# A state-space and LoRA feed-forward kernel with another prologue, another first head, and the skip term added to the taps

### What is the reference?

```python
mask = arange(L) < length[:, None]
u_m = x * mask[:, None, :]
dtA = (-exp(log_A_real) + 1j * A_imag) * exp(log_dt)[:, None]
K = 2 * real(einsum('hn,hnl->hl', C * (exp(dtA) - 1) / A, exp(dtA[:, :, None] * arange(L))))
y = (causal_convolution(u_m, K) + u_m * D[:, None]) * mask[:, None, :]
base = y @ W_base.T + b_base
rw, sel = top_k(y @ W_router.T, 2)            # softmax over the two
lora = einsum('ter,te,eor->to', einsum('td,erd->ter', y, A), w, B) * 2.0
out = x + base + lora
```

### What does the change do?

The weight words are loaded, all eight units without waiting, into the memory of their low parts, and are turned into low parts in place, all by VectorE. The second operand of the LoRA product gets its own words. The prologue's powers are made before the coefficients, ScalarE copies the first head's table out of them, and the states of head 0 begin from those. TensorE runs 36 transposes of the identity twice in the prologue. Head 0 of the linear layer takes the products with the high weights first and those with the low weights last. The first group of four heads stands outside the loop on every engine. The skip term D is added to tap 0 in the tables, so that the taps need only a copy and a subtraction; the sum of the taps moves from the third head of a group to the second. In the last head all of segment 0 and a part of segment 1 go ahead of the turn of the LoRA operand.

The core of the diff:

```diff
         w_hi = sb("w_hi", [P, NC, COLS], F32R)
+
+        with nc.sbuf_tensor("w_words", [P, NC, COLS], F32) as w_words, nc.sbuf_tensor("b2_words", [P, O], F32) as b2_words:
+            pass
         w_lo = sb("w_lo", [P, NC, COLS], F32R)
+        b2_lo = sb("b2_lo", [P, O], F32R)
         b2_hi = sb("b2_hi", [P, O], F32R)
...
-            return slots[:, (u % RING) * COLS:(u % RING + 1) * COLS]
+            return w_words[:, u, :]
 
         def bank(name):
...
         def over_pairs(q):
             return cur[:, q, :].unsqueeze(2).broadcast_to([P, GP, NPOS])
 
-        def tables(engine, g, first=False):
+        def powers(engine, g):
+
+            if not isinstance(g, int) or g > 0:
+                engine.wait_ge(tab_stored, 64 * g)
+                engine.wait_ge(k_summed, g)
+            engine.wait_ge(sincos_ready, 3 * g + 3)
+            engine.tensor_tensor(comb[:, 1, :, 0:NPOS], decay[:], sines[:], ALU.mult).then_inc(powers_ready, 1)
+            engine.tensor_tensor(comb[:, 0, :, 0:NPOS], decay[:], cosines[:], ALU.mult).then_inc(powers_ready, 1)
+            engine.wait_ge(powers_ready, 2 * g + 2)
+
+        def tables(engine, g):
+
             done = [0]
 
             def then(ins):
                 ins.then_inc(tab_chain, 1)
                 engine.wait_ge(tab_chain, TAB_STEPS * g + done[0])
 
-            if not first:
-                engine.wait_ge(tab_stored, 64 * g)
-                engine.wait_ge(k_summed, g)
-            engine.wait_ge(sincos_ready, 3 * g + 3)
             e_re, e_im = comb[:, 0, :, 0:NPOS], comb[:, 1, :, 0:NPOS]
             f_re, f_im = comb[:, 0, :, FCOL:FCOL + NPOS], comb[:, 1, :, FCOL:FCOL + NPOS]
-            engine.tensor_tensor(e_im, decay[:], sines[:], ALU.mult)
-            then(engine.tensor_tensor(e_re, decay[:], cosines[:], ALU.mult))
             engine.tensor_tensor(term_a[:], e_re, over_pairs(2), ALU.mult)
             then(engine.tensor_tensor(term_b[:], e_im, over_pairs(3), ALU.mult))
             then(engine.tensor_tensor(f_re, term_a[:], term_b[:], ALU.subtract))
+            engine.tensor_tensor(comb[:, 0, :, FCOL], comb[:, 0, :, FCOL], cur[:, 5, :], ALU.add).then_inc(taps_ready, 1)
             engine.tensor_tensor(term_a[:], e_im, over_pairs(4), ALU.mult)
             then(engine.tensor_tensor(term_b[:], e_re, over_pairs(3), ALU.mult))
             then(engine.tensor_tensor(f_im, term_a[:], term_b[:], ALU.subtract))
             then(engine.tensor_tensor(comb[:, :, :, LAM_IM], comb[:, 1, :, P].unsqueeze(1).broadcast_to([P, 2, GP]),
                                       signs[:], ALU.mult))
             assert done[0] == TAB_STEPS
+            if isinstance(g, int) and g == 0:
+                engine.wait_ge(early_tab, 5)
             engine.tensor_tensor(comb[:, 1, :, LAM_RE], comb[:, 0, :, LAM_RE], signs[:, 0, :],
                                  ALU.mult).then_inc(comb_ready, 1)
 
...
+            load_xt(0, 0)
             sp.dma_start(len_row[:], bass.AP(lengths.tensor, 0, [[0, P], [1, B]])).then_inc(lens_in, 16)
-            load_unit(0)
-            load_unit(1)
-            load_xt(0, 0)
-            sp.dma_start(d_rows[:], skip).then_inc(d_in, 16)
-            load_unit(2)
-            load_unit(3)
...
             sp.wait_ge(zeros_ready, 1)
             sp.dma_start(bass.AP(k_dram, 0, [[2 * KROW, H], [KROW, 2], [1, P]]), zeros).then_inc(pad_stored, 16)
+            for u in range(HALF, NC):
+                load_unit(u)
             load_xt(1, 1)
-            sp.dma_start(ym[:].rearrange("p c n -> p (c n)"), b2).then_inc(b2_in, 16)
+            sp.dma_start(b2_words[:], b2).then_inc(b2_in, 16)
             sp.dma_start(bias_rows[:], bass.AP(b_base.tensor, 0, [[0, P], [1, O]])).then_inc(bias_in, 16)
+            store_k(0)
+            sp.wait_ge(pad_stored, 16)
+            sp.wait_ge(k_stored, 32)
+            load_toep(0, 0)
             store_tables(0)
-            store_k(0)
...
+            load_toep(1, 1)
             sp.wait_ge(tab_stored, 64)
             for h in range(1, UNROLL - 1):
                 load_tab(h, h)
-            sp.wait_ge(pad_stored, 16)
-            sp.wait_ge(k_stored, 32)
+            for h in range(UNROLL):
+                load_x(h, h)
             for h in range(2):
-                load_toep(h, h)
...
             decay_argument(0)
-            pool.wait_ge(comb_ready, 1)
             low_f(pool, 0, 0)
-            for u in range(DVE_UNITS, NC):
-                pool.wait_ge(wt_hi_ready, u + 1)
-                pool.tensor_tensor(w_lo[:, u, :], unit_words(u), w_hi[:, u, :].bitcast(F32),
...
                 act.activation(y_hi[:, j % 2, c, :], ym[:, c, :], ACT.Copy).then_inc(y_hi_ready, 1)
 
             act.wait_ge(const_ready, 1)
+            preload(ACT.Exp)
+            split_u(0, 0, 16)
+            weight_high(0)
+            weight_high(1)
+            group_decay(0)
             preload(ACT.Sin)
-            weight_high(0)
             group_sincos(0)
-            weight_high(1)
             act.wait_ge(half_angle, 1)
             act.activation(small[4][:, 0:HP], small[2][:, 0:HP], ACT.Sin, scale=0.5).then_inc(half_sin, 1)
             act.activation(small[5][:, 0:HP], small[3][:, 0:HP], ACT.Sin, scale=-0.5,
                            bias=half_pi[:]).then_inc(half_sin, 1)
-            preload(ACT.Exp)
-            group_decay(0)
-            split_u(0, 0, 16)
+
+            re_rows, im_rows = comb[0:N, 0, 0, :], comb[0:N, 1, 0, :]
+            act.wait_ge(powers_ready, 2)
+            act.activation(tab[0:N, 0, 0:NPOS], re_rows[:, 0:NPOS], ACT.Copy).then_inc(early_tab, 1)
+            act.activation(tab[N:P, 0, 0:P], im_rows[:, 0:P], ACT.Copy).then_inc(early_tab, 1)
+            act.activation(tab[N:P, 0, LAM_RE:LAM_RE + 1], re_rows[:, P:NPOS], ACT.Copy).then_inc(early_tab, 1)
+            act.activation(tab[0:N, 0, LAM_IM:LAM_IM + 1], im_rows[:, P:NPOS], ACT.Copy).then_inc(early_tab, 1)
+            act.activation(tab[N:P, 0, LAM_IM:LAM_IM + 1], im_rows[:, P:NPOS], ACT.Copy,
+                           scale=-1.0).then_inc(early_tab, 1)
+            split_g(0)
             weight_high(2)
-            weight_high(3)
-            act.wait_ge(comb_ready, 1)
-            for half in range(2):
-                act.activation(tab[half * N:(half + 1) * N, 0, 0:TROW - 1], comb[0:N, half, 0, 0:TROW - 1],
-                               ACT.Copy).then_inc(tab_loaded[0], 8)
-            act.wait_ge(tab_loaded[0], 16)
-            split_gf(0, 0)
-            split_u(1, 1, 16)
-            act.wait_ge(b2_in, 16)
-            act.activation(b2_hi[:], ym[:].rearrange("p c n -> p (c n)"), ACT.Copy,
-                           scale=SCALING).then_inc(b2_hi_ready, 1)
-            act.wait_ge(ksum_chain, 1)
-            act.wait_ge(pad_stored, 16)
+            act.wait_ge(early_tab, 5)
             first_state(0)
             cross_terms(0, 0, 1)
+            weight_high(3)
             cross_terms(0, 0, 2)
             split_state(0, 0)
             for c in range(3, NV):
                 cross_terms(0, 0, c)
-                weight_high(RING + c - 3)
+                if c == 4:
+                    act.wait_ge(tab_chain, TAB_STEPS - 1)
+                    for half in range(2):
+                        act.activation(tab[half * N:(half + 1) * N, 0, FCOL:FCOL + NPOS],
+                                       comb[0:N, half, 0, FCOL:FCOL + NPOS], ACT.Copy).then_inc(tab_loaded[0], 8)
+                    act.wait_ge(tab_loaded[0], 16)
+                    split_f(0)
             split_state(0, 1)
-            act.wait_ge(tab_loaded[1], 16)
-            split_gf(1, 1)
+            preload(ACT.Exp)
+            split_u(1, 1, 16)
+            for u in range(HALF, HALF + 2):
+                weight_high(u)
             split_y(0, 0, 0)
             split_y(0, 0, 1)
+            act.wait_ge(tab_loaded[1], 16)
+            split_g(1)
+            split_f(1)
+            for u in range(HALF + 2, NC):
+                weight_high(u)
+            act.wait_ge(b2_in, 16)
+            act.activation(b2_hi[:], b2_words[:], ACT.Copy, scale=SCALING).then_inc(b2_hi_ready, 1)
             early_states(1, 1)
             split_u(2, 2, 32)
             act.wait_ge(tab_loaded[2], 16)
-            split_gf(2, 2)
+            split_g(2)
+            split_f(2)
 
             def head(i, j, t=None):
                 if i_left(i, 1):
...
-                    dve.tensor_tensor(k_full[:, :, 0], k_full[:, :, 0], d_rows[:, bass.ds(GP * g, GP)],
-                                      ALU.add).then_inc(ksum_chain, 1)
-                elif n == 2:
-                    dve.wait_ge(ksum_chain, KSUM_STEPS * g + 2)
-                    dve.tensor_copy(k_split[:, 0, :, :], k_full[:]).then_inc(k_ready, 1)
-                else:
-                    dve.wait_ge(k_ready, 2 * g + 1)
-                    dve.tensor_tensor(k_split[:, 1, :, :], k_full[:], k_split[:, 0, :, :].bitcast(F32),
-                                      ALU.subtract).then_inc(k_ready, 1)
```

(260 more changed lines are left out.)

18 lines of the change are left out of this document (4 added, 14 removed).

### Where does the old version spend its time?

How to read it: one execution, slowest core, us unless ns; L and a number is a source line. 1 busy time by engine, 2 the same in 40 slices (tenths; PEclk the granted TensorE clock), 3 DMA queues, 4 the chain that set the end, 5 groups by cost and what they waited for, 6 DMA issues and landing times.

```text
span 1243.1 us, 22693 instructions
## 1 busy us (share of the span) xinstructions
PE 1185.4 (95%) x6496; PEld 1129.0 (91%) x6496; DVE 815.8 (66%) x2413; ACT 639.1 (51%) x1533; POOL 545.9 (44%) x506
## 2 busy tenths in 40 slices
PE   1599999999999999999999999999999999999998
PEld 0599999999999999999999999999999999999998
DVE  8766667566676666667576676666667576666663
ACT  5564645445464554645455464554645455463450
POOL 1563633535354353633535354353534535354331
PEclk9999999999999999999999999999999999999999
DMA  5433323424323333323423323332323423323310
GB/s 200 172 93 105 114 82 116 131 76 123 118 77 114 123 99 95 118 87 108 131 81 118 118 84 106 123 106 89 121 90 102 131 88 111 118 92 99 123 38 34
DMA packets 65714, 132.16 MB, mean 106 GB/s; under 512 B 6436, under 2 KB 39972, under 8 KB 65700
## 3 DMA queue, kind: packets, MB, share of 16 engines
q1 hardware_dynamic: 65700, 132.00, 33.3%
HBM read 89.80 MB, written 42.17 MB: 106 GB/s over the span
## 4 chain that ended last, share of the span: by engine, by line
PE 88%; DVE 6%; issue 2%; ACT 1%; POOL 1%; DMA 1%; DVEq 0%; ACTq 0%
PE ps_base L959 61%; PE ps_y L945 7%; PE ps_y L952 6%; PE ps_u L935 6%; PE ps_base L971 6%; DVE k_full L692 2%; POOL w_lo L436 1%; PE ps_h L977 1%; PE ps_h L966 1%; ACT ps_y L508 1%; DVE state L730 1%; DVE slots L776 1%; PE ps_h L927 0%; DVE state L722 0%; DVE k_split L696 0%
## 5 line engine op out<-in xcount | busy, mean ns | idle before, releaser
L959 PE MATMUL ps_base<-w_hi,y_hi 128*128 128x388 f32 (+1 forms) x1536 | 531.5, 346 | 12.8 <-DVE slots L776 12.8
L959 PE MATMUL ps_base<-w_lo,y_hi 128*128 128x388 f32 (+1 forms) x1536 | 520.9, 339 | 0.0
L959 PE MATMUL ps_base<-w_hi,y_lo 128*128 128x388 f32 (+1 forms) x1536 | 520.3, 339 | 0.0
L959 PEld LDWEIGHTS ps_base<-w_hi,y_hi 128*128 128x128 f32 x1536 | 289.2, 188 | 27.7 <-issue 23.5
L272 POOL TENSOR_TENSOR s_lo<-state,s_hi 128x512 fp32r<-128x512 f32 x127 | 165.3, 1302 | 303.9 <-ACT s_hi L513 301.6
L959 PEld LDWEIGHTS ps_base<-w_lo,y_hi 128*128 128x128 f32 x1536 | 289.2, 188 | 0.0
L959 PEld LDWEIGHTS ps_base<-w_hi,y_lo 128*128 128x128 f32 x1536 | 288.8, 188 | 0.0
L278 POOL TENSOR_TENSOR y_lo<-ym,y_hi 128x512 fp32r<-128x512 f32 x64 | 82.5, 1289 | 316.7 <-ACT y_hi L529 316.7
L507 ACT ACTIVATE ps_y<-state,tab 64x128 f32<-64x128 f32 x384 | 139.8, 364 | 136.9 <-DVE state L730 133.2
L730 DVE TENSOR_TENSOR state<-state,ps_y 128x128 f32<-128x128 f32 x384 | 110.2, 287 | 152.0 <-ACT ps_y L508 149.9
L529 ACT ACTIVATE y_hi<-ym 128x512 fp32r<-128x512 f32 x128 | 78.8, 632 | 153.4 <-DVE ym L735 153.4
(11 more groups left out here) (132 smaller groups left out, 1576.5 us busy)
## 6 DMA issues: line engine op xcount, KB each, us to landing
xt_slot<-in_xt_dram SPq DMA_DIRECT2D x64, 512.0 KB, 3.9
slots<-in_x_dram SPq DMA_DIRECT2D x64, 512.0 KB, 3.4
out_dram<-slots SPq DMA_DIRECT2D x63, 512.0 KB, 2.9
tab_dram<-comb SPq DMA_DIRECT2D x64, 129.5 KB, 2.4
toep<-k_dram SPq DMA_DIRECT2D x64, 128.0 KB, 3.2
tab<-tab_dram SPq DMA_DIRECT2D x63, 129.5 KB, 3.3
slots<-in_w_all_dram SPq DMA_DIRECT2D x8, 580.0 KB, 5.5
ym<-in_b_dram SPq DMA_DIRECT2D x1, 512.0 KB, 9.1
```

What stands on the lines that cost most here:

```text
L959: mm = pe.matmul(ps_base[s][:, 0:SEG[s + 1] - SEG[s]], y[:, j % 2, c, :], w[:, c, SEG[s]:SEG[s + 1]], start=(c == 0 and n == 0), stop=(c = ...
```

### How long did it take before?

| what | before |
| --- | --- |
| time, median of 3 runs | 1244.97 us (1244.8 to 1245.41) |
| profiled execution: its time, its span | 1245.25 us, 1243.1 us |
| granted TensorE clock, mean of the span | 1.00 |
| PE busy | 1185.4 us (95%) |
| DVE busy | 815.8 us (66%) |
| ACT busy | 639.1 us (51%) |
| POOL busy | 545.9 us (44%) |
| PE busy in 0 to 50 us of the span | 10.37 us |
| one matmul of the linear layer (L959) | 339 to 346 ns |
| the two crossed products of a state step (L507, L508) | 364 ns and 370 ns |
| the sum that ends a state step (L730) | 287 ns |

### What was expected?

TensorE was taken to set the time from the second head on, the last weights to hold the prologue. Sum: 1245.0 - 12.8 (bank waits) - 0.9 (last head) - 8.5 (prologue) = 1222.8 us; predicted 1223 us, range 1217 to 1230 us.

### What happened to the run time?

Faster: a run takes 1.4% less time than it did.

| what | before | after |
| --- | --- | --- |
| time, median (before 4 runs, after 4 runs) | 1245.19 us | 1226.88 us (1226.81 to 1228.58) |
| ratio after to before | | 0.9856, 95% interval 0.9839 to 0.9873 |
| profiled execution: its time, its span | 1245.25, 1243.1 us | 1228.58, 1226.8 us |
| granted TensorE clock, mean of the span | 1.00 | 0.987 |
| PE busy | 1185.4 us | 1198.6 us, 12.5 us of it the transposes |

The profiled execution of after is the slowest of its four by 1.7 us, so its split has that uncertainty. The split, head 1's start and the last head's part (from the start of its linear layer to the end of the span) taken from the two traces: 71.95 - 71.63 = 0.3 us from the prologue and head 0; 15.0 us from the heads between; 19.28 - 18.30 = 1.0 us from the last head.

A forecast was written before the change was run, and what follows sets the result against it.

The forecast's parts named there:

- the prologue and head 0: Before head 1: weights no longer gate the start, head 0 takes 22.5 us, head 1 begins at 63.5 us, -8.5 us.
- The steady part: Groups of four heads: removing the 2.00 us addition of D ends TensorE's 15 waits for an emptied bank, -12.8 us.
- The tap operations between two state steps: Second head of a group: with the tap sum, they could delay the bank some 2 us in each of 15 groups.
- strongest way to the slower side: Tap work delays the bank and head 0's order gives back the prologue's gain: about 1262 us; chance of slower 0.02.
- The last head: Last head: more work covers the 1.7 us wait for the LoRA operand, about 0.8 us stays bare, -0.9 us.
- The prologue's start: Prologue: no weights gate head 0's linear work, which begins at about 41 us instead of 51.8 us.

### Why the prediction came out near, with one step wrong

The forecast was 1223 us (1217 to 1230); measured was 1226.88 us, a gain of 18.3 us where 22.2 us had been summed. One step of that sum was far off: the prologue and head 0 were to give 8.5 us and gave about 2 us. That the time fell inside the range is partly luck, for the steady heads gave about 2 us more than was summed.

**The main cause: VectorE no longer waits behind GpSimd once in a group.** The kernel before added D to the first taps on VectorE, both inputs in SBUF, 0.42 us after GpSimd had begun its 2.40 us addition of the bias. The tiny operation ended with GpSimd's and so took 2.00 us instead of 0.15 us; the state steps and the emptying of the bank came late, and TensorE waited, 15 times, 12.8 us in all. With the skip term inside the taps and nothing else changed the kernel took 1230.43 us beside 1245.98 us, 15.5 of the 18.3 us. With only GpSimd's addition of the bias moved behind its next operation in that head, and the addition of D left in place, it took 1228.96 us beside 1245.29 us, and the addition took 0.14 us. With fixed columns instead of ones found with the loop's register it still took 2.00 us, and the time stayed (ratio 0.9997). The Trainium skill, page "SBUF — State Buffer", section "SBUF: two separate sides", says that VectorE and GpSimd share one pair of SBUF ports as an exclusive lock: when a VectorE operation has two SBUF inputs and the GpSimd operation reads SBUF, the one that starts first holds the pair for its whole instruction and the other is fully blocked. The traces agree with it: 2.00 us beside the bias addition, 0.14 us without it.

**The steady part was foreseen and a little undersized.** The step was: the 2.00 us operation goes, so the wait goes, -12.8 us. The heads between the first and the last gained 15.0 us. Each wait was also followed by a slower start of the products behind it (8.68 us against 8.44 us for the 48 products of a head), 15 times 0.24 us. Together these are 16.4 us, and moving GpSimd's addition alone gave 16.3 us. The kernel after keeps 15.0 us of them: an undisturbed head takes 182.15 - 163.96 = 18.19 us there instead of 18.16 us, and there are 62 between the first and the last; why it takes longer is not shown. The forecast blamed the operation but did not ask why 2 by 2 elements take 2.00 us.

**The tap operations between two state steps did no harm.** The forecast's strongest way to the slower side was that they delay the bank by some 2 us in each group, and that head 0's new order gives the prologue's gain back. The first half did not come true; the second did for the most part, as told below. The tap operations run while GpSimd adds the bias (159.55 to 161.94 us), and each takes 0.41 us there as in the prologue; both read the sums in PSUM, and neither has two inputs in SBUF. The timeline of VectorE after:

```profile
161.23 0.41 DVE L714 CAST k_split<-ps_h 2x256 fp32r<-2x256 f32 x1 [1.09 <-PE ps_h L995]
161.68 0.41 DVE L716 TENSOR_TENSOR k_split<-ps_h,k_split 2x256 fp32r<-2x256 f32 x1
```

**The last head was right**: -0.9 us forecast, 19.28 - 18.30 = 1.0 us less measured.

**The prologue's start was right, head 0 was not: this is the step that failed.** The forecast had the linear work of head 0 begin at about 41 us (it began at 40.1 us, before at 51.8 us) and gave head 0 22.5 us, 2.3 us more than before, so that head 1 would begin at 63.5 us, -8.5 us. Head 0 took 31.5 us and head 1 began at 71.63 us, -0.3 us in that trace; by the medians, 18.3 us less 15.5 us of the taps and 1.0 us of the last head, the new prologue gave about 2 us. The forecast named the waits for the low weights, the states and the routing, but those 2.3 us were all that it gave for them, and it had no term for the clock. Head 0 took 11.3 us more than before. Three things stood behind that:

- Head 1's input product came behind 24 products, and VectorE had five low weights to make first, so that its recurrence began near 48.7 us and ended at 58.1 us. TensorE waited 3.15 us for it. With the input product and the first two state steps put first, the recurrence ended 1.5 us earlier, at 56.6 us, and the time was 1225.51 us.
- Behind the recurrence VectorE had the low part of b2 (1.13 us), a split of 2.23 us, and the whole routing ahead of the LoRA operand, with TensorE idle for another 2 us. The split takes 1.22 us as a rule; this one ran beside a 1.88 us operation of GpSimd. A low weight, 1.36 us as a rule, took 3.56 us beside the bias addition; that addition had itself begun beside another low weight and took 3.52 us instead of 2.40 us.
- TensorE ran part of head 0 at half clock: the first 24 products and the eight last took 7.27 us and 2.05 us, against 4.3 us (24 times the 0.177 us between two products at full clock) and 1.42 us. More transposes kept the full clock for the first 24 and gave nothing back (1230.94 us), since VectorE held head 1 and the transposes themselves delayed head 0 by 2.2 us. They did not lift the clock for the last eight (2.10 us).

No single one of these is the cause. The four traces with the new head 0 have one form: from the end of head 1's recurrence it takes 8.9 us on VectorE and ScalarE until the LoRA operand is ready, and then 4.7 us on TensorE, where the clock is granted at half for most of it, or 3.2 us at full clock, until head 1 begins:

| kernel | recurrence ends | to the LoRA operand | TensorE | head 1 begins |
| --- | --- | --- | --- | --- |
| after | 58.10 us | 8.85 us | 4.68 us | 71.63 us |
| with more transposes | 60.51 us | 8.88 us | 4.73 us | 74.12 us |
| with the order changed | 56.58 us | 8.86 us | 3.20 us | 68.64 us |
| with the order changed and five of eight low weights nearly left out | 53.60 us | 8.85 us | 4.74 us | 67.19 us |

In the last of them the recurrence waited for ScalarE's high weights, and 1.5 us went to the half clock. Of the 3.7 us that are left over the forecast's 63.5 us, those 1.5 us are one part; the others were not tried one by one. What the two sets of 36 transposes bring stays open too: the kernel without them was not run.

### What carries over to other kernels?

- A tiny VectorE operation with a duration far above that of its twin elsewhere in the trace may be waiting: look at what GpSimd is doing at that moment, and whether the two end together. Moving GpSimd's long operation by one place gave 16.3 us here, nearly as much as the whole rewrite.
- Work that is taken off a prologue and put into the first round of the loop is not gone. Add up the load of every engine in that round, not only TensorE's, and start the recurrence that the next round needs before it.

### What did the runs show of the hardware?

- The granted clock that the profile shows did not everywhere match the pace of the products. In the kernel before it reads 1.00 throughout, and yet 7 products start in 2 us and then 13 (stretches of 2 us; the columns are length, PE, PE weight load, DVE, ACT and POOL busy with counts, granted clock, DMA share, GB/s):

```profile
52.00:54.00 2.00, 2.00 (x7) 2.00 (x7) 0.98 (x3) 1.52 (x5) 2.00 (x2) 1.00 0.00 0
54.00:56.00 2.00, 2.00 (x13) 2.00 (x13) 1.14 (x4) 1.58 (x4) 1.56 (x2) 1.00 0.01 4
```

  In the kernel after the profile shows the level at half, 1.2 GHz, in 42 to 44 us with 8 products in 2 us. Head 0 of before started at the same pace, one product in 0.32 us. So the mean clocks of 0.987 and 1.00 do not by themselves say how much clock the kernel after lost against before.
- After a wait of 0.85 us with the clock granted in full, the next 48 products took 8.68 us instead of 8.44 us, in each of the 15 groups of the kernel before.
